# A third buffer pair for V, and V made one group further ahead, in a transformer layer on 8 cores

### Which function is being tuned?

```python
k = einsum('ihd,bpd->biph', W_K, x); q = ...W_Q...; v = ...W_V...      # x layer-normed
scores = einsum('biph,biqh->biqp', k, q)
mask = tril(ones((pos, pos)))
attn = softmax((scores * mask - 1e10 * (1 - mask)) / sqrt(128))
z = einsum('biqp,biph->biqh', attn, v)
x = x + einsum('df,bqf->bqd', W_O, z_flat)
n = layernorm(x)
x = x + (sigmoid(n @ Q(w1).T) * (n @ Q(w2).T)) @ Q(w3).T
# Q(w) = clip(round(w / (mean|w| + 1e-8)), -1, 1)
```

### What does the change do?

V of group g+2, not of g+1, is made beside the heads of group g, in three buffer pairs in turn. V of group 2 is partly made in the start lists (steps 0 and 1, between the matmuls of heads 1 and 2), and its steps 2 and 3 stand in head 2; the repeated list has no V left for heads 13 and 14. The weights of V are loaded and split one group earlier to match; the fourth load (V of group 2) is issued ahead of head 0's block moves. A few other steps of the start lists stand in another order. The scratch space set aside for DMA descriptors is set to 1,024.

```diff
@@ -40,13 +40,14 @@
 HALVES = QT // LB
 HW = Q // HALVES
 LAST = H - 1
+VB = 3
 WARM_UP = 10
 
 PE_BEFORE = [
     ("L", 0, 0), ("L", 1, 0), ("V", 0, 0), ("L", 2, 0), ("V", 0, 1), ("L", 3, 0), ("QK", 0, 0), ("QK", 0, 1), ("QK", 0, 2),
-    ("S", 0, 0), ("S", 0, 1), ("V", 0, 2), ("S", 0, 2), ("S", 0, 3), ("V", 0, 3), ("QK", 1, 0), ("QK", 1, 1), ("V", 1, 0),
-    ("V", 1, 1), ("S", 1, 0), ("QK", 1, 2), ("S", 1, 1), ("V", 1, 2), ("S", 1, 2), ("V", 1, 3), ("S", 1, 3), ("QK", 2, 0),
-    ("QK", 2, 1), ("QK", 2, 2),
+    ("S", 0, 0), ("S", 0, 1), ("V", 0, 2), ("V", 0, 3), ("S", 0, 2), ("S", 0, 3), ("QK", 1, 0), ("QK", 1, 1), ("QK", 1, 2),
+    ("V", 1, 0), ("S", 1, 0), ("V", 1, 1), ("V", 1, 2), ("S", 1, 1), ("S", 1, 2), ("V", 1, 3), ("S", 1, 3), ("V", 2, 0),
+    ("QK", 2, 0), ("QK", 2, 1), ("QK", 2, 2), ("V", 2, 1),
 ]
 PE_HEAD = [
     ("S", 0, 0), ("S", 0, 1), ("AV", -2, 0), ("S", 0, 2), ("AV", -2, 1), ("S", 0, 3), ("AV", -2, 2), ("AV", -2, 3), ("V", 0, 0),
@@ -62,14 +63,14 @@
     ("UP", 1, 5), ("DN", 1, 0), ("DN", 1, 1), ("DN", 1, 2), ("DN", 1, 3), ("DN", 1, 4), ("DN", 1, 5),
 ]
 ACT_BEFORE = [
-    ("W", 0, 0), ("L", 0, 0), ("W", 0, 1), ("L", 1, 0), ("V", 0, 0), ("L", 2, 0), ("L", 3, 0), ("V", 0, 1), ("QK", 0, 0),
-    ("QK", 0, 1), ("QK", 0, 2), ("S", 0, 0), ("S", 0, 1), ("V", 0, 2), ("W", 0, 2), ("S", 0, 2), ("V", 0, 3), ("W", 0, 3),
-    ("QK", 1, 0), ("S", 0, 3), ("QK", 1, 1), ("V", 1, 0), ("W", 0, 4), ("V", 1, 1), ("QK", 1, 2), ("W", 0, 5), ("S", 1, 0),
-    ("S", 1, 1), ("W", 1, 4), ("V", 1, 2), ("S", 1, 2), ("V", 1, 3), ("S", 1, 3), ("QK", 2, 0), ("QK", 2, 1), ("PH", 0, 0),
-    ("QK", 2, 2), ("W", 1, 5), ("PH", 0, 1), ("PH", 0, 2), ("PH", 0, 3),
+    ("W", -1, 0), ("L", 0, 0), ("W", -1, 1), ("L", 1, 0), ("L", 2, 0), ("V", 0, 0), ("L", 3, 0), ("V", 0, 1), ("QK", 0, 0),
+    ("QK", 0, 1), ("QK", 0, 2), ("S", 0, 0), ("S", 0, 1), ("V", 0, 2), ("W", -1, 2), ("S", 0, 2), ("V", 0, 3), ("W", -1, 3),
+    ("QK", 1, 0), ("S", 0, 3), ("QK", 1, 1), ("QK", 1, 2), ("W", 0, 0), ("V", 1, 0), ("S", 1, 0), ("V", 1, 1), ("W", 0, 1),
+    ("V", 1, 2), ("S", 1, 1), ("W", 0, 2), ("V", 1, 3), ("S", 1, 2), ("V", 2, 0), ("S", 1, 3), ("W", 1, 0), ("QK", 2, 0),
+    ("QK", 2, 1), ("PH", 0, 0), ("QK", 2, 2), ("PH", 0, 1), ("V", 2, 1), ("PH", 0, 2), ("W", 1, 1), ("PH", 0, 3),
 ]
 ACT_HEAD = [
-    ("S", 0, 0), ("S", 0, 1), ("W", 0, 4), ("W", 0, 5), ("S", 0, 2), ("S", 0, 3), ("AE", -2, 0), ("V", 0, 0), ("PH", -1, 0),
+    ("S", 0, 0), ("S", 0, 1), ("W", 0, 0), ("W", 0, 1), ("S", 0, 2), ("S", 0, 3), ("AE", -2, 0), ("V", 0, 0), ("PH", -1, 0),
     ("QK", 1, 0), ("PH", -1, 1), ("PH", -1, 2), ("PH", -1, 3), ("QK", 1, 1), ("QK", 1, 2), ("V", 0, 1),
 ]
 ACT_AFTER = [
@@ -84,9 +85,9 @@
     ("N", 0, 0), ("N", 1, 0), ("NA", 0, 0), ("NA", 1, 0), ("N", 2, 0), ("L", 0, 0), ("N", 3, 0), ("NA", 2, 0), ("L", 1, 0),
     ("NA", 3, 0), ("V", 0, 0), ("L", 2, 0), ("L", 3, 0), ("V", 0, 1), ("QK", 0, 0), ("QK", 0, 1), ("QK", 0, 2), ("S", 0, 0),
     ("S", 0, 1), ("TR", 0, 0), ("TR", 0, 1), ("S", 0, 2), ("V", 0, 2), ("S", 0, 3), ("V", 0, 3), ("TR", 0, 2), ("QK", 1, 0),
-    ("TR", 0, 3), ("QK", 1, 1), ("V", 1, 0), ("S", 1, 0), ("R", 0, 0), ("V", 1, 1), ("QK", 1, 2), ("S", 1, 1), ("TR", 1, 0),
-    ("TR", 1, 1), ("S", 1, 2), ("V", 1, 2), ("S", 1, 3), ("V", 1, 3), ("TR", 1, 2), ("TR", 1, 3), ("R", 1, 0), ("QK", 2, 0),
-    ("QK", 2, 1), ("QK", 2, 2),
+    ("QK", 1, 1), ("TR", 0, 3), ("QK", 1, 2), ("R", 0, 0), ("S", 1, 0), ("V", 1, 0), ("V", 1, 1), ("S", 1, 1), ("TR", 1, 0),
+    ("V", 1, 2), ("TR", 1, 1), ("S", 1, 2), ("S", 1, 3), ("V", 1, 3), ("TR", 1, 2), ("V", 2, 0), ("TR", 1, 3), ("QK", 2, 0),
+    ("QK", 2, 1), ("QK", 2, 2), ("R", 1, 0), ("V", 2, 1),
 ]
 DVE_HEAD = [
     ("S", 0, 0), ("V", -1, 1), ("S", 0, 1), ("TR", 0, 0), ("S", 0, 2), ("TR", 0, 1), ("S", 0, 3), ("TR", 0, 2), ("TR", 0, 3),
@@ -136,14 +137,14 @@
 
 def v_step(t, i):
 
-    return ((t + 1) // HG, i) if t % HG else (t // HG, HG + i)
-
-
-def w_step(t, i):
+    return ((t + 3) // HG, i) if t % HG else ((t + 2) // HG, HG + i)
+
+
+def w_steps(t):
 
     if t % HG == 0:
-        return ("qk_0", t // HG + 1) if i == 0 else ("o", t // HG)
-    return ("qk_1", (t + 1) // HG) if i == 0 else ("v", (t + 3) // HG)
+        return [("qk_0", t // HG + 1), ("o", t // HG)] + [("v", 2)] * (t == 0)
+    return [("qk_1", (t + 1) // HG), ("v", (t + 5) // HG)]
 
 
 def all_steps(before, head, after, extra):
@@ -153,6 +154,8 @@
         for kind, at, i in head:
             if kind == "V":
                 step = (kind, *v_step(t + at, i))
+                if step[1] >= NG:
+                    continue
             else:
                 step = (kind, t + at, i)
             if step not in steps:
@@ -164,14 +167,14 @@
 
 
 W_FIRST = [("v", 0), ("qk_0", 0), ("qk_1", 0), ("v", 1)]
-W_ORDER = W_FIRST + [w_step(t, i) for t in range(LAST) for i in range(2)]
+W_ORDER = W_FIRST + [key for t in range(LAST) for key in w_steps(t)]
 W_ORDER = [(part, g) for part, g in W_ORDER if g < NG]
 W_AT = {key: n for n, key in enumerate(W_ORDER)}
 
 
 def w_key(t, i):
 
-    return W_FIRST[i] if (t, i) < (0, 4) else w_step(t, i - 4)
+    return W_FIRST[i] if t < 0 else w_steps(t)[i]
 
 
 LIMITS = [(("G", 0, 0), ("QK", 5, 2))]
@@ -231,7 +234,7 @@
 
         q = {n: sb(f"q_{n}", [P, Q], f32r) for n in HL}
         k = {n: sb(f"k_{n}", [P, S], f32r) for n in HL}
-        v = {(b, n): sb(f"v_{b}_{n}", [P, KB, GW], f32r) for b in range(2) for n in HL}
+        v = {(b, n): sb(f"v_{b}_{n}", [P, KB, GW], f32r) for b in range(VB) for n in HL}
         probs = [sb(f"probs_{b}", [P, PROBS_AT[QT]]) for b in range(2)]
         probsT = {n: sb(f"probsT_{n}", [P, KB, Q], f32r) for n in HL}
         lastT = {n: v[0, n][:, :, :].rearrange("p a b -> p (a b)").rearrange("p (n q) -> p n q", q=Q) for n in HL}
@@ -440,7 +443,7 @@
             load_w("o", 0)
             sp.dma_start(stream[:, :, :], xq_blocks).then_inc(xq_in, 16)
             load_ff(ABS_OF[0])
-            for part, g in W_FIRST[:-1]:
+            for part, g in W_FIRST:
                 sp.wait_ge(w_split, W_AT[part, g] + 1)
                 load_w(part, g + 1)
             for t in range(LAST):
@@ -452,7 +455,7 @@
                     for c in range(NB):
                         sp.dma_start(turned[t % 2][c * BLK:(c + 1) * BLK, a * ROW:(a + 1) * ROW],
                                      probs[t % 2][a * BLK:(a + 1) * BLK, c * ROW:(c + 1) * ROW]).then_inc(moved[t % 2], 16)
-                for part, g in W_FIRST[-1:] * (t == 0) + [w_step(t, i) for i in range(2)]:
+                for part, g in w_steps(t):
                     if g + 1 < NG:
 
                         sp.wait_ge(w_split, W_AT[part, g] + 1)
@@ -542,9 +545,9 @@
                 for n in range(QT * (t > 0)):
                     turned_lo(t - 1, n)
                 if t < LAST:
-                    for i in range(2):
-                        if w_step(t, i) in W_AT:
-                            split(w_step(t, i))
+                    for key in w_steps(t):
+                        if key in W_AT:
+                            split(key)
                 if t == 2:
                     hold(ff_abs, 1)
                     for i in range(DT):
@@ -583,11 +586,11 @@
                     sc.activation(qk_part("hi", i), pj_bank(kind, h, i)[:, :], ACT.Copy,
                                   scale=-SCALE if i == 1 else 1.0).then_inc(pj_hi, 1)
                 elif kind == "V":
-                    if h >= 2:
-
-                        act.wait_ge(av_done, AV_AT["AV", HG * (h - 2) + 1, QT - 1] + 1)
+                    if h >= VB:
+
+                        act.wait_ge(av_done, AV_AT["AV", HG * (h - VB) + 1, QT - 1] + 1)
                     pj_ready(act, pj_done, kind, h, i)
-                    dst = v[h % 2, "hi"][:, 2 * i:2 * i + 2, :].rearrange("p a b -> p (a b)")
+                    dst = v[h % VB, "hi"][:, 2 * i:2 * i + 2, :].rearrange("p a b -> p (a b)")
                     sc.activation(dst, pj_bank(kind, h, i)[:, :], ACT.Copy).then_inc(pj_hi, 1)
                 elif kind == "S":
                     if i == 0 and h >= 2:
@@ -691,7 +694,7 @@
                     lo_part(qk_part("lo", i), pj_bank(kind, h, i)[:, :], qk_part("hi", i), pj_out, -SCALE if i == 1 else None)
                 elif kind == "V":
                     dve.wait_ge(pj_hi, HI_AT[kind, h, i] + 1)
-                    hi, lo = (v[h % 2, n][:, 2 * i:2 * i + 2, :].rearrange("p a b -> p (a b)") for n in HL)
+                    hi, lo = (v[h % VB, n][:, 2 * i:2 * i + 2, :].rearrange("p a b -> p (a b)") for n in HL)
                     lo_part(lo, pj_bank(kind, h, i)[:, :], hi, pj_out)
                 elif kind == "S":
                     if (h, i) == (0, 0):
@@ -839,7 +842,7 @@
                         skip = skipped(kb, r0)
                         dst = z_place(h, u)[:, r0 * P + skip - c0:r1 * P - c0]
                         for m, p in (("hi", "hi"), ("lo", "hi"), ("hi", "lo")):
```

(6 more changed lines are left out.)

### What does the profiler show before the change?

The page is one execution under the profiler, slowest core; times in us unless marked ns, Lnnn a source line. Parts: engine busy times, 40 slices in busy tenths (PEclk is TensorE's granted clock), DMA queues, the critical chain, the costliest instruction groups (busy, mean ns, idle before and its releaser), DMA issues.

```text
span 310.7 us, 5214 instructions; the slowest of 8 cores (307.0 to 310.7 us)
## 1 busy us (share of the span) xinstructions
PE 289.8 (93%) x1750; PEld 259.5 (84%) x1750; DVE 218.1 (70%) x444; ACT 185.2 (60%) x362; POOL 179.4 (58%) x143
## 2 busy tenths in 40 slices
PE   6699996889999999999999999999999999893995
PEld 6678975779897898989898989889898989882995
DVE  5758785567776877777778786868686877637364
ACT  1437676567676667666666667575748474830362
POOL 3503308292828869696969697969696445522000
PEclk9699997899999999999999999999999999998699
DMA  6911348474744444446535257534342424000001
GB/s 143 321 50 37 83 105 211 110 209 123 203 128 108 131 105 136 100 138 188 141 77 162 66 143 208 143 98 122 77 125 65 106 68 104 0 2 1 0 2 68
DMA packets 20746, 34.23 MB, mean 110 GB/s; under 512 B 4592, under 2 KB 8176, under 8 KB 20720
## 3 DMA queue, kind: packets, MB, share of 16 engines
q1 hardware_dynamic: 20720, 33.90, 40.7%
HBM read 13.70 MB, written 0.52 MB: 46 GB/s over the span
## 4 chain that ended last, share of the span: by engine, by line
PE 84%; SPq 4%; DMA 3%; DVE 3%; issue 2%; ACT 2%; POOL 0%; ACTq 0%; DVEq 0%; POOLq 0%
PE pj L765 40%; PE scores L765 18%; PE z_bank L858 17%; PE scores L890 4%; SPq L453 3%; DMA arena<-xk 2%; PE pj L900 2%; PE scores L842 1%; DMA raw_qkv<-wqkv 1%; PE pj L827 1%; ACT probs L603 1%; ACT k_hi L583 1%; PE scores L782 1%; ACT probsT_hi L612 1%; DVE stats L673 0%
## 5 line engine op out<-in xcount | busy, mean ns | idle before, releaser
L531 POOL TENSOR_TENSOR probsT_lo<-arena,probsT_hi 128x1024 fp32r<-128x1024 f32 (+3 forms) x60 | 92.3, 1570 | 68.0 <-ACT probsT_hi L612 68.0
L603 ACT ACTIVATE probs<-scores,neg_max 128x256 f32<-128x256 f32 (+3 forms) x60 | 47.8, 797 | 40.0 <-DVE neg_max L703 38.8
L703 DVE CUSTOM_DVE_ANT_0 scores<-scores,hidden_keys 128x256 f32<-128x256 f32 (+1 forms) x64 | 53.0, 831 | 25.1 <-PE scores L765 25.1
L712 DVE STREAM_TRANSPOSE probs<-probs 128x256 f32<-128x256 f32 (+3 forms) x60 | 50.4, 841 | 8.7 <-ACT probs L603 8.7
L612 ACT ACTIVATE probsT_hi<-arena 128x1024 fp32r<-128x1024 f32 (+3 forms) x60 | 41.0, 740 | 0.1
L765 PE MATMUL pj<-w_v_hi,xT_hi 128*128 128x256 f32 x128 | 37.4, 292 | 2.9 <-DVE xT_lo L654 2.7
L765 PE MATMUL scores<-k_hi,q_hi 128*128 128x512 f32 (+1 forms) x96 | 36.3, 378 | 3.2 <-ACT probs L603 1.8
L591 ACT ACTIVATE v_hi<-pj 128x512 fp32r<-128x512 f32 x32 | 19.2, 599 | 32.9 <-PE pj L765 32.9
L765 PE MATMUL pj<-xT_hi,w_qk_hi 128*128 128x512 f32 x96 | 38.3, 399 | 0.0
L858 PE MATMUL z_bank<-probsT_hi,v_hi 128*128 128x64 f32 (+3 forms) x120 | 37.4, 312 | 0.9 <-POOL probsT_lo L531 0.9
L858 PE MATMUL z_bank<-probsT_lo,v_hi 128*128 128x64 f32 (+3 forms) x120 | 38.0, 317 | 0.0
(11 more groups left out here) (103 smaller groups left out, 679.8 us busy)
## 6 DMA issues: line engine op xcount, KB each, us to landing
arena<-probs SPq DMA_DIRECT2D x240, 80.0 KB, 2.1
raw_qkv<-wqkv SPq DMA_DIRECT2D x24, 256.0 KB, 3.3
raw_ff<-w SPq DMA_DIRECT2D x3, 704.0 KB, 4.8
raw_o<-wo SPq DMA_DIRECT2D x8, 256.0 KB, 3.0
raw_ff<-w SPq DMA_DIRECT2D x2, 640.0 KB, 6.5
arena<-xk SPq DMA_DIRECT2D x4, 256.0 KB, 4.9
stream<-xq SPq DMA_DIRECT2D x1, 512.0 KB, 8.2
out<-stream SPq DMA_DIRECT2D x2, 256.0 KB, 2.2
```

The lines of the kernel that those rows point to most:

```text
L531: gp.tensor_tensor(turned_probs("lo", r), cells_of(turned[h % 2], r), turned_probs("hi", r).bitcast(f32), ALU.subtract).then_inc(pl_done, 1)
L603: sc.activation(cells_of(probs[h % 2][:, :], i), by_cell(src), ACT.Exp, bias=neg_max[:, h, i:i + 1], scale=-1.0, accum_out=row).then_inc(s ...
L703: ve.tensor_tensor_reduce(out=tile, in0=tile, in1=hidden_keys[:, S - keys_of(i):], scale=1.0, scalar=LARGEST, op0=ALU.add, op1=ALU.min, ac ...
L712: ve.transpose(own, own).then_inc(tr_done, 1)
```

### How long did it take before?

| | before |
|---|---|
| median of 3 runs | 312.56 us (310.87 to 312.87) |
| the profiled execution: time | 312.53 us |
| its span on the slowest core (core 5) | 310.7 us |
| spans of the eight cores | 307.0 to 310.7 us |
| TensorE busy (matmul) | 289.8 us, 93% |
| VectorE busy | 218.1 us, 70% |
| ScalarE busy | 185.2 us, 60% |
| GpSimd busy | 179.4 us, 58% |
| chain that ended last | PE 84%, SPq 4%, DMA 3%, DVE 3%, issue 2%, ACT 2% |

### What was expected?

TensorE's stream was taken to bound the late heads, with idle time early. Gains of 1.9 + 0.6 us from filled waits and 1.8 us from clock make 4.3 us: 312.56 - 4.3 = 308.3 us, range 305.0 to 312.0.

### Did it help?

New time over old: 1.0064, so slower.

The changed kernel takes 314.35 us (median of 10 runs), the kernel before 312.23 us in the runs beside it: ratio 1.0064, 95% interval 1.0045 to 1.0083. It is 0.6% slower; the forecast was 308.3 us, range 305.0 to 312.0.

The account below looks back on a forecast made before the run.

Parts of the forecast that it names:

- TensorE's stream bounds the late heads: Late heads: only TensorE's own stream sets the pace, busy 14.98 of 15 us; VectorE has 11.24, ScalarE 9.52 us.
- one V step is 1.43 us: TensorE: each V step is 12 matmuls taking 1.43 us.
- the matmul work stays the same: Whole kernel: the change moves V steps but leaves their number as it is.
- shortens both by 2.9 us, 5.7 in all, as long as TensorE still limits them: Heads 13 and 14: two V steps leave each, saving 5.7 us in all while TensorE sets the pace.
- something for moved V to fill at the start: TensorE's wait at 60.9 us: moved V was to fill 0.6 of its 0.82 us.
- the start would swallow 4.3 of the 5.7 us: Early stretch: moved V costs little, with 1.9 and 0.6 us of waits filled and 1.8 us of slow clock regained.
- another load takes that place, one cast later: ScalarE ahead of head 0's cast: the 0.98 us wait for V 2's weights goes; a different load stands there, uncosted.
- The strongest case on the other side: Start: two more V steps delay head 0's chain and head 2's exponentials 2.9 us, plus a 1.5 us load wait; 314 us.
- two thirds of what the lower clock costs behind the gap: Score matmuls and other work after TensorE's early idle time: 1.8 of 2.8 us lost at half clock was to return.
- the gap: TensorE's 2.7 us idle from 46 to 54 us, last on ScalarE's exponential; moved V was to fill 1.9 us.

### Why was the prediction wrong?

**The cause of the measured outcome.** Moving V freed TensorE time and brought two new losses of like size. At the start, the cast of the weights of V 3 (V of the fourth group) stands ahead of head 2's exponentials on ScalarE and waits up to 2.64 us for its load, and TensorE waits up to 2.82 us behind it and then runs on at the lower clock; with that cast alone moved behind the first exponentials the kernel took 310.36 us instead of 314.35. At the end, heads 13 and 14 have no V left to cover two short chains; with the order of the same steps changed in those two heads alone it took 310.92 us. With both edits it took 307.18 us, and its trace has 4.0 us less at the start and 2.9 us less at the end than that of the changed kernel. Either loss alone would have left the kernel 0.3 to 0.5% faster than before; together they make it 0.6% slower.

**Right: TensorE's stream bounds the late heads, one V step is 1.43 us, and the matmul work stays the same.** Busy time is 289.8 us before and 289.4 us after, and the heads that keep their V still take 15.75 us.

**Wrong, and the largest miss: taking two V steps out of each of heads 13 and 14 "shortens both by 2.9 us, 5.7 in all, as long as TensorE still limits them".** The condition was taken for granted. From the first matmul of head 13's scores to the second half of head 15's third score tile the kernel before needed 34.62 us (226.38 to 261.00), the changed one 32.69 us (229.75 to 262.44): 1.9 us saved instead of 5.7, so this term was 3.8 us too large. TensorE was busy for 14.98 of 15 us only because V stood in front of two chains: one to the low part of z, for which it now waits 0.86 us in each of the two heads, and one from the last K through VectorE's queue to the next head's first exponential, for which it waits 1.08 us in head 14 and 0.34 us in head 15; 3.1 us of waits together. Four V steps of unused work put back into the same places raised the time by only 2.1 us for 5.7 us of matmuls, and the new order of the same steps brought the two heads from 29.0 to 26.7 us. The kernel before showed the size of it: its one head without V, head 2, has a wait of 0.82 us in it and one of 1.08 us behind it. The forecast counted the first as something for moved V to fill at the start and did not carry it over to the two heads that lose their V.

**Half right: the start would swallow 4.3 of the 5.7 us of V work moved there, in TensorE's waits and in slow clock won back.** It swallowed 2.8. From the first V matmul to the first scores of head 3 the changed kernel needs 58.92 us (11.68 to 70.60) and the kernel before 54.89 (11.25 to 66.14), so 4.0 us of the 5.7 show, and another 1.1 us come back when head 3's wait of 1.08 us is gone. V did fill waits there: that of 1.09 us ahead of head 2's scores and the 0.82 us ahead of head 0's output projection are gone. What failed is the step on ScalarE's wait for weights: that of 0.98 us for V 2 goes, and "another load takes that place, one cast later". That load was put at no cost in the sum; it cost up to 2.82 us of TensorE's time, and with it the clock that was to come back. The strongest case on the other side named this wait at 1.5 us and gave 314 us, close to the measured 314.35 us, but by another route: it explained most of the loss by two V steps ahead of head 0's casts. That part did not happen: the first product of head 0's probabilities with V starts 0.88 us later than before (50.43 for 49.55 us), 0.43 us of which this core was late from its first V matmul on.

**Wrong: two thirds of what the lower clock costs behind the gap, 1.8 of 2.8 us, come back.** From head 2's third score tile to the end of head 0's product the slowest core takes 7.76 us where it took 8.25: 0.5 us came back. With the cast moved behind the exponentials all of it did: 5.47 us, and a granted clock of 1.00 on all eight cores from 44 to 64 us. The 2.8 us were the right size (8.25 - 5.47).

**The sum on the slowest cores.** Up to head 3's first scores +4.0, head 3 -1.1, from head 13 to head 15 -1.9, a later first V matmul on this core +0.4, the rest behind head 15's scores +0.2: 1.6 us, the difference of the spans (310.7 to 312.3). The medians differ by 2.1 us; the half microsecond between the two is not explained.

**How the order on an engine makes a load urgent.** ScalarE sat idle for 2.64 us although the input of the exponential two instructions further on had been there since 50.5 us. The Trainium skill, page "Perfetto Trace Analysis", section "Tensor Engine Instruction (MATMUL, LD_WEIGHTS)", says that ScalarE, VectorE and GpSimd take their work strictly first in, first out; the trace agrees, with this 2.64 us, and so does the kernel with the cast moved: 4.0 us from the place of one instruction.

### What carries over to other kernels?

A stretch in which one engine is 100% busy is not yet bound by that engine alone: before taking work out of it, look at what the work stands in front of, best in a place where the same work is already missing. Follow each reordered load to the instruction that needs it, and ask what stands behind that instruction in the same queue; a cast of weights for later must not stand ahead of an exponential needed now. When such waits are taken out one by one, judge the layout only after all of them are gone: here the same change is worth +0.6% or -1.5%.

### What was not expected of the hardware?

A load of 256 KB took 6.29 us to land when 16 block moves of 80 KB each were issued from 0.47 us behind it, and a load of the same size took 3.97 us as the first of three in the kernel before; the waits for the late one scatter over the eight cores from 0.71 to 2.64 us. Whether the moves or the other cores' traffic slow it was not separated.

The length of TensorE's waits did not by itself tell whether the clock fell. In the changed kernel each core stood twice from 49 to some 54 us, 1.56 to 3.71 us in all, and all eight then fell to the lower level (0.50 to 0.57 in the lowest stretch of 2 us). With the cast moved each stood once, for 0.51 to 1.09 us, and all eight stayed at 1.00 from 44 to 64 us. In the kernel before six cores stood 1.09 us and then 0.70 to 0.76 us: two of them stayed at 1.00, four fell to 0.50. What separates these is open.

At the lower level matmuls of 512 columns start 0.43 us apart (54.67, 55.09, 55.52 us in the changed kernel), at the higher 0.23 us. The Trainium skill, page "TensorE: Matmul & The Clock Gate", section "Wait — 56ns, not 53.3ns?", gives 426.7 ns for this at the lower level, with which the trace agrees, and 215.7 ns at the higher; here the trace has 0.23 us, and the measurement decides.
